# Graph network, two layers: the key words of the one-hot comparison held as fp32

**Profiler page.** How to read it: one execution, slowest core, us unless ns; L and a number is a source line. 1 busy time by engine, 2 the same in 40 slices (tenths; PEclk the granted TensorE clock), 3 DMA queues, 4 the chain that set the end, 5 groups by cost and what they waited for, 6 DMA issues and landing times.

```text
span 3337.1 us, 101261 instructions
## 1 busy us (share of the span) xinstructions
PE 2862.9 (86%) x36267; PEld 2471.8 (74%) x36268; DVE 1928.2 (58%) x5104; ACT 846.8 (25%) x2075; POOL 2445.9 (73%) x2412
## 2 busy tenths in 40 slices
PE   3199899899898898898969889998988989989998
PEld 3177777777777777787758777787877878778787
DVE  8855455455555555554576555565655556555565
ACT  2022222222222222222222222222222222222221
POOL 5077777777777777777747777777777777777775
PEclk9998889788888888888869998998999989999998
DMA  5022222222222222222212222222222222222222
GB/s 121 18 56 57 52 57 57 52 57 58 51 58 54 55 57 51 58 57 52 58 59 57 50 57 50 57 56 51 56 51 56 55 51 56 52 57 50 56 56 52
DMA packets 95766, 185.40 MB, mean 56 GB/s; under 512 B 42344, under 2 KB 42350, under 8 KB 95592
## 3 DMA queue, kind: packets, MB, share of 16 engines
q0 software_dynamic: 75264, 119.37, 17.8%
q1 hardware_dynamic: 20483, 65.80, 6.2%
HBM read 177.93 MB, written 7.07 MB: 55 GB/s over the span
## 4 chain that ended last, share of the span: by engine, by line
PE 60%; POOL 15%; issue 7%; DMA 7%; ACT 5%; DVE 5%; ACTq 0%; SPq 0%; DVEq 0%; POOLq 0%
PE ps L903 27%; PE ps L919 16%; POOL gath L566 15%; PE ps L883 10%; DMA gath<-table,idx 7%; PE ps L871 5%; ACT agg L722 4%; PE ps L924 1%; DVE swork L1129 1%; DVE swork L1130 1%; PE ps L893 1%; ACT idx L654 1%; ACT swork L750 0%; PE ps L933 0%; DMA onehot<-in_src 0%
## 5 line engine op out<-in xcount | busy, mean ns | idle before, releaser
L566 POOL DMA_INDIRECT gath<-table,idx x2352 | 2412.5, 1026 | 843.9 <-issue 699.6
L1265 DVE TENSOR_TENSOR swork<-swork,iotaT 128x768 bf16<-128x768 bf16 (+2 forms) x1580 | 752.6, 524 | 632.9 <-PE ps L903 622.1
L903 PE MATMUL ps<-h,swork 128*128 128x192 bf16 x8722 | 963.7, 267 | 0.0
L903 PEld LDWEIGHTS ps<-h,swork 128*128 128x128 bf16 x8722 | 790.9, 106 | 95.5 <-issue 70.6
L871 PE MATMUL ps<-onehot,gath 128*64 128x128 bf16 (+1 forms) x10584 | 540.5, 235 | 324.2 <-DMA gath<-table,idx 290.9
L871 PEld LDWEIGHTS ps<-onehot,gath 128*64 128x64 bf16 (+1 forms) x10584 | 481.7, 121 | 379.0 <-issue 363.7
L722 ACT ACTIVATE agg<-ps 65x384 f32<-65x384 f32 (+1 forms) x784 | 377.1, 490 | 927.9 <-PE ps L871 896.6
L883 PE MATMUL ps<-W,agg 65*96 65x65 f32 (+1 forms) x6272 | 600.5, 256 | 3.5
L883 PEld LDWEIGHTS ps<-W,agg 65*96 65x96 f32 (+1 forms) x6272 | 583.6, 173 | 12.7 <-issue 8.9
L919 PE MATMUL ps<-skeyhot,swork 128*64 128x288 bf16 x7056 | 587.0, 292 | 0.0
L732 ACT ACTIVATE swork<-ps 128x192 bf16<-128x192 f32 x784 | 259.8, 331 | 1274.0 <-PE ps L903 1273.9
(11 more groups left out here) (178 smaller groups left out, 870.5 us busy)
## 6 DMA issues: line engine op xcount, KB each, us to landing
swork<-sorted_src SPq DMA_DIRECT2D x100, 512.0 KB
gath<-table,idx POOLq DMA_INDIRECT x2352, 2.5
table<-h SPq DMA_DIRECT2D x10, 495.0 KB, 3.4
out_x<-h SPq DMA_DIRECT2D x5, 280.0 KB
xs<-in_x SPq DMA_DIRECT2D x1, 960.0 KB
onehot<-in_src SPq DMA_DIRECT2D x2, 288.0 KB
agg<-in_dst SPq DMA_DIRECT2D x2, 288.0 KB
onehot<-in_edge_type SPq DMA_DIRECT2D x2, 288.0 KB
```

What stands on the lines that cost most here:

```text
L566: nc.gpsimd.indirect_dma_start(out=gath[:, b, c, 0:3 * DP], out_offset=None, in_=table[l], in_offset=bass.IndirectOffsetOnAxis(ap=idx[:, b ...
L903: last = nc.tensor.matmul(ps_pick[j % 2], sends[:, j % DEEP, t - c0, :], h3[:, t, :, 0:D], start=(t == c0), stop=(t == c1 - 1))
L1265: piece = nc.vector.tensor_tensor(sends[:, j % DEEP, t0 - c0:t1 - c0, :].rearrange("p t (k e) -> p t k e", e=8), offset[:, j * P:(j + 1) * ...
```

**Old kernel.**

| | before |
|---|---|
| median of 3 runs, us | 3321.93 (3321.59 to 3329.96) |
| profiled execution, us | 3339.23 |
| its span, us | 3337.1 |
| TensorE matmul busy | 2862.9 us, 86% |
| GpSimd busy | 2445.9 us, 73% |
| VectorE busy | 1928.2 us, 58% |
| ScalarE busy | 846.8 us, 25% |
| gathers, line 566, GpSimd | 2352, mean 1026 ns, median 947 ns, longest 3462 ns |
| TensorE idle until a gather landed | 290.9 us |
| chain that ended last | PE 60%, POOL 15%, issue 7%, DMA 7%, ACT 5%, DVE 5% |

**Computes.**

```python
h = relu(layernorm(x))                       # x: 6250 x 64, fp32
x = x + layer0(h, weight0, src[:100000], ...)
h = relu(layernorm(x))
x = x + layer1(h, ...)
# in both layers, for every edge e of 200000 (dst is sorted):
#   agg[dst[e], type[e], :] += h[src[e], :]          (16 types in layer 0, 32 in layer 1)
# layer 0: out[n] = sum_r agg[n, r] @ weight0[r]
# layer 1: rel_weights = einsum('rb,bio->rio', coeff, basis)
#          out[n] = sum_r agg[n, r] @ rel_weights[r] / max(in_degree[n], 1)
#                   + h[n] @ self_weight + bias
```

**Modification.** The tile `keyw` is allocated with the default type, fp32, in place of bf16. Line 1226, which writes it, and line 1236, which reads it, are the same; the other input of line 1236, `iotaK`, and its output stay bf16. All values are whole numbers that decide only equality.

```diff
         iotaK = [sb(f"iotaK{l}", [P, HALVES[l], RC, NW], bf16) for l in range(2)]
-        keyw = sb("keyw", [P, 2, GT, 8], bf16)
+        keyw = sb("keyw", [P, 2, GT, 8])
         iotaS = sb("iotaS", [P, SPAN])
```

**Outcome.** Slower: a run takes 3.5% more time than it did.

| | before | after |
|---|---|---|
| median, us | 3322.66 | 3440.73 (3432.67 to 3443.2) |
| ratio, 95% interval | | 1.0346 (1.0323 to 1.0369) |
| span of the profiled execution, us | 3337.1 | 3441.2 |
| VectorE busy, us | 1928.2 | 2125.6 |
| gathers busy, us (mean ns) | 2412.5 (1026) | 2515.9 (1070) |

Each median is of four executions. Span, busy times and counts are of one profiled execution of each kernel. That of before took 3339.23 us, 17 us above the median; that of after took 3443.2 us, 2.5 above. So the two spans differ by 104 us where the medians differ by 118.

The account below looks back on a forecast made before the run. The prediction took GpSimd's back-to-back gathers to bound the kernel. Longer holds by the comparisons, 145 us in layer 1 and 30 us in layer 0, add 175 us to 3322.66 us: 3497 us, range 3430 to 3565.

Parts of the forecast that it names:

- GpSimd bounds the kernel, though its bar is shorter than TensorE's: GpSimd's 2352 gathers: waiting for hardly anything but 0.30 us of issue, 1.25 us each, 24 a turn make 30 us.
- One fp32 operand takes the comparison to the fp32 rate, 245 us more of VectorE: Two-operand comparison on VectorE: 955 to 1758 ns for 1536 elements, 557 ns to about 0.98 us for 768.
- The fp32 operand does not release the gathers: Comparison with one fp32 operand: still holds up a gather that begins inside it, until the comparison's end.
- The way to a faster kernel: Rival: an fp32 comparison no longer holds gathers, giving back 70 us in layer 1, about 3250 us; faster 0.03.
- The mean hold rises from 0.36 to 1.13 us in layer 1 and from 0.12 to 0.38 us in layer 0: Gather hold per comparison, four a turn, 49 turns a layer: 150 us more in layer 1, 51 us in layer 0.
- the sum took 145: Added gather holds: 145 us in layer 1 and 30 us in layer 0, 175 us in all, nearly all on the path.
- VectorE's own time vanishes, a later one-hot hides: VectorE's 245 us more: most alone would vanish, as VectorE idles over a third; a later one-hot hides behind TensorE's waits.
- a formula with a random phase: Mean hold by an operation of length L against a 1.25 us gather cycle: L x L / 2.5, or L - 0.63 if longer.

**Why the kernel lost 118 us, and where the prediction was right and wrong.**

**The main cause.** GpSimd issues 24 gathers a turn back to back, each 0.94 us and 0.30 us of issue, and within a layer it waits for hardly anything else: that queue sets the time. A `tensor_tensor` instruction of VectorE with two SBUF inputs, as the comparison is, holds a gather that starts inside it until it ends. The fp32 key word made the comparison last 1754 in place of 955 ns (layer 1) and 954 in place of 557 ns (layer 0), so that one comparison outlasts a whole gather cycle of 1.25 us in layer 1. The time by which the comparisons held gathers rose from 42 to 168 us. Other holds fell by some 23 us, and the gathers' busy time grew by 103.4 us where the profiled span grew by 104.1 us. With the same slow comparisons cut into halves the kernel took 3343.5 us (3330.35 before the change on that chip), though VectorE was busier than ever; with the bf16 comparisons kept and the same time added to VectorE as a sum with one SBUF input it took 3346.67 us (3321.98 before on that chip); with the slow comparisons uncut, 3440.73 us (3322.66 before).

**"GpSimd bounds the kernel, though its bar is shorter than TensorE's": right.** Its bar is 74% against 84%, as 0.30 us of issue per gather isn't counted busy. After the change 16 of 2352 gathers waited for ScalarE's indices, 95.1 us in all with 89.8 of them in one wait, and 71 for TensorE, none longer than the 0.30 us of issue. Both layers grew with their holds: by 89.0 us for 89.2 in layer 1, by 10.7 for 14.3 in layer 0.

**"One fp32 operand takes the comparison to the fp32 rate, 245 us more of VectorE": right.** 239 us were measured, and the 4-byte operation of the same size in the trace before (1758 ns) gave the length within 4 ns. The Trainium skill, VectorE: DVE Perf Modes, section "The perf-mode tier table (the rule you actually need)", has two-operand operations at twice the rate for bf16 in SBUF and at the single rate for fp32. The trace agrees, and shows that a mixed pair goes with the fp32: 1754 ns.

**"The fp32 operand does not release the gathers": right.** The way to a faster kernel was that a slow comparison might stop holding. Both the fp32 and the bf16 comparison hold. What counts there is the second SBUF input and not the rate: of two fp32 instructions of nearly one length put ahead of each bf16 comparison, the addition with two SBUF inputs (0.87 us) held gathers by 44 us in layer 1, while the sum with one (0.85 us) had 125 gathers starting inside it and held none. The price of that way was too high as well: it counted 70 us for what the comparisons held in layer 1 before, and the trace before has 38. The Trainium skill, SBUF — State Buffer, section "Who interferes with whom", says that an operation with two SBUF inputs contends with a GpSimd instruction that reads SBUF, and that `tensor_reduce` never contends on this chip. The runs agree with both, and the gathers do read their indices from SBUF. The same section tells of a probe in which `tensor_tensor` did not stall a DMA issued by GpSimd, and infers that such a DMA needs only the write side of the shared ports. Here it does stall one, by the whole rest of its length: a gather of 1.91 us in place of 0.94. The measurement decides.

**"The mean hold rises from 0.36 to 1.13 us in layer 1 and from 0.12 to 0.38 us in layer 0": this term was mis-sized.** It counted a gather's phase as random. Measured, a comparison holds 0.19 before and 0.71 us after in layer 1, 0.02 and 0.13 us in layer 0. One reason the trace shows: two of the four comparisons of a turn stand back to back, and after a gather let go by the first, the next gather comes to its sensitive point some 1.24 us later (0.82 to its end, 0.30 of issue, 0.12 to the point), when little of the second is left; that second one holds 0.41 us where the first holds 0.76. With two short instructions put between the pair, the second held 0.78 us, but another comparison of the turn fell from 0.91 to 0.59, and the kernel took the same time (ratio 1.0338 in place of 1.0346). And the phase isn't random: in layer 0 one place of the turn's order holds 0.01 us on average and another 0.25 us, with comparisons of the same length. What fixes the phase was not taken apart. So 104 us more held by the comparisons in layer 1 came where the sum took 145, and 23 in layer 0 where it took 30. The term's value for before, 0.36 us, could have been counted in the trace before, which has 0.19.

**What the sum left out:** a gather held once is later for what comes next, and the picks' one-hots and scatter keys (lines 1265 and 1278) held less than before. They gave back 10 us in layer 1 and 7 in layer 0, with the rest some 23 us. So the holds of all gathers grew by 104 us where 175 had been forecast. By the medians the kernel lost 118 us; the 14 us between the two figures are how far the profiled execution of before lay above its median, less the same for after; what made that execution the slower one was not taken apart. The range of 3430 to 3565 held the time, near its low end.

**"VectorE's own time vanishes, a later one-hot hides": right but for a small rest.** The same time added to VectorE as a sum, without a second SBUF input, cost 25 us by the medians and 10 by the profiled spans, and there the gathers' busy time rose by the same 10 us. Whether the other 15 are VectorE's time or the scatter between executions stays open. A slow comparison with no hold at all (its key words in PSUM, so that one input is in SBUF) has no measured time.

**What to carry to other kernels.**

Where GpSimd issues gathers back to back, look first for VectorE instructions with two SBUF inputs, and at the longest of them rather than at their total: here what one cost went mostly by its length against the gather's cycle of 1.25 us. Count the holds in the trace before, instruction by instruction, rather than by a formula with a random phase; that formula was too high here by half or more. Keeping 16-bit operands on both sides nearly halves the length (955 against 1754 ns); cutting it in two gave most of the loss back though VectorE got busier by it. Before a cost is taken from busy time, see whether the busy time of some other engine grows by what the span does.

**What the runs showed of the hardware.**

- An fp32 addition in line 1255 with one input in PSUM and one in SBUF, 3.48 us long, held no gather, while the addition of line 1355, just after it, the same size and both inputs in SBUF, did (timeline after, start of layer 1):

```profile
1745.13 3.48 DVE L1255 TENSOR_TENSOR xs<-xs,ps 128x3200 f32<-128x3200 f32 x1
1746.34 0.94 POOL L566 DMA_INDIRECT gath<-table,idx  x1 [0.30 <-issue]
1747.59 0.94 POOL L566 DMA_INDIRECT gath<-table,idx  x1 [0.30 <-issue]
1748.84 4.31 POOL L566 DMA_INDIRECT gath<-table,idx  x1 [0.30 <-issue]
1748.91 3.43 DVE L1355 TENSOR_TENSOR xs<-xs,biasB 128x3200 f32<-128x3200 f32 x1
```

- Two SBUF inputs are not the only thing that holds a gather. Line 1278, a `tensor_scalar` with one tensor input in SBUF (int16 in, bf16 out), does it too: in layer 1 it held gathers by 13.7 us before and 21.9 us after. And it goes the other way as well: line 1278 itself takes 0.52 us when it starts 0.1 to 0.2 us into a gather (56 cases in layer 1 before), and 0.71 us on average when it starts 0.8 to 0.9 us into one (96 cases). In the timeline before, the first below holds the gather of 3238.48, which ends 0.82 us after it, and the second is itself the longer for the gather of 3241.24:

```profile
3238.35 0.52 DVE L1278 TENSOR_SCALAR skeyhot<-siotaK,skeys 128x1152 bf16<-128x1152 int16 x1 [0.64 <-PE ps L919]
3238.48 1.21 POOL L566 DMA_INDIRECT gath<-table,idx  x1 [0.30 <-issue]
...
3241.24 0.96 POOL L566 DMA_INDIRECT gath<-table,idx  x1 [0.30 <-issue]
3241.77 0.72 DVE L1278 TENSOR_SCALAR skeyhot<-siotaK,skeys 128x1152 bf16<-128x1152 int16 x1
```

- A gather is let go at the boundary between two instructions of VectorE even when they stand back to back with no idle time: the gather of 2570.28 in the timeline after ends at 2571.94, 0.82 us after the first of the two comparisons begun at 2569.37, with the second running. That fits halves of 0.95 us costing so much less than one of 1.75 us.
- The kernel with halved fp32 comparisons is within 0.4% of the kernel with bf16 ones, though its comparisons keep VectorE busy for 561 us in place of 294.
